# Attention, layer norms and a quantised linear layer on one core: values weighted in two turns per group, layer norm outputs on GpSimd

## The chip, the cores and the metric

The kernel runs on one core of a Trainium2 chip. The metric is device time in microseconds (us) of one execution. The kernel runs over all 8 batches in one launch. The engines of the core are TensorE (PE in the profile, PEld for its weight loads), VectorE (DVE), ScalarE (ACT), GpSimd (POOL) and SyncE (SP), which issues nearly all transfers.

## The reference

The input x is 8 batches x 512 tokens x 128 channels, float32. One block is computed: causal attention with 16 heads of 8 channels, a residual and a layer norm, then a linear layer whose inputs and weights are rounded to a 6-bit grid per block of 32 channels, another residual and another layer norm.

```python
q = concat([q_c, rope(q_e)]); k = concat([k_c, rope(k_e)])       # 8 channels a head
scores = where(causal, q @ k.T * DH**-0.5, -inf)
y = softmax(scores) @ v
x = layernorm(x + y @ Wc)                                          # x1 below
out = xd @ wd.T + bias          # xd, wd: x and weight rounded to the FP6 grid
x = layernorm(x + out)
def layernorm(x): return (x - mean(x)) / sqrt(var(x) + 1e-5)
```

## The kernel before

Everything is written out by hand with semaphores; there is no planner. The function `all_steps` runs `step(b)` for b = -1 to 8 on each engine. A step has four groups g of four heads each (16 heads), and a group has 11 slots s. Each engine walks the same table of (b, g, s) and does, in a fixed order, what belongs to it in that slot. Three stages of the attention run side by side, shifted by groups; n = 4b + g numbers the groups.

- Group n + 2 gets its **query scores** (L575, masked by L579) in `sq_ps`: six tiles a group, two slots a tile, from which DVE takes the row maxima (`neg_max`, L897). `sq_ps` holds two tiles, so tile t + 2 is written once DVE has reduced tile t (`sq_taken`).
- The maxima of group n + 1 are cut into three bf16 parts by GpSimd in slot 0 (L1160, L1195, L1201), transposed by TensorE in slot 3 (L525), copied by ScalarE (L739) and laid into `q_stack` by a DMA, so that the next product subtracts them.
- Group n gets its **key scores** (L600), one tile a slot in slots 0 to 9, in the two buffers of `sk_ps`. ScalarE takes the exponential of each (L795) into `probs`. Key tile u waits until the exponential of tile u - 2 is through.
- GpSimd clears the part above the diagonal: L1210 in slots 4 and 8, the last two (L1219, L1223) in slot 1 of the next group.
- Group n - 1 is **weighted**: `weigh_values` (L608) multiplies `probs` by the values, four heads side by side in four column strips of TensorE, into `o_ps`. The table `turns` (L605) spreads this over slots 0, 3 and 6: key block 0 (512 queries), key block 1 (384), and key blocks 3 and 2 (128 and 256). `cleared` (L606) says how many clearings each turn waits for. Every second group ScalarE copies `o_ps` out (L789).

The rest of the layer is strewn over the same slots, and goes through one PSUM bank, `misc`, whose uses `misc_uses` lists. For the steady batches (b = 2 to 5) it matters where these stand:

- group 1, slots 5 to 9: output projection (L540), residual r1 (L950), its statistics (L820, L825), then on GpSimd in slot 9 `scale_and_shift(0)` (L1170): variance + epsilon (L1164), power -1/2 (L1167), minus the mean (L1173) and their product `shift` (L1177).
- group 2, slots 0 to 3: ScalarE makes `x1`, the output of the first layer norm, one block of 128 tokens a slot (L758). DVE needs it in slot 4 (`amax`, L959), slots 6 to 9 and group 3 hold the rounding on DVE (L962 to L1014).
- group 0, slots 6 to 9: residual r2 and its statistics, `scale_and_shift(1)`; group 1, slots 0 to 3: ScalarE makes `out_sb` (L747), which SyncE stores in group 2.
- group 2 on GpSimd, for b = 0 to 5, also the split of the rotary projections of batch b + 2: `c_parts` (slot 2, L1253), `e_sin` (slot 4, L1258), `e_rot` (slot 6, L1264), `e_rest` (slot 9, L1269). ScalarE waits for `e_rot` in slot 8 (`e_parts`, L772), in front of the exponential of that slot.

After the last step comes a tail for the last batch with lines of its own (L655 on), in which DVE makes the layer norm outputs.

## Time and profile before

| what | value |
|---|---|
| median of 3 runs | 414.56 us (412.45 to 417.53) |
| the profiled execution | 412.58 us |
| its span, first to last instruction | 411.1 us |
| outside the span | 1.5 us |
| mean granted TensorE clock | 0.936 of full speed |

The span is that of the instructions that the profiler recorded. The steady part repeats: `amax` (L959) starts at 158.88, 201.65, 244.41 and 287.16 us, one batch every 42.8 us. Times of day below are microseconds from the span's start, and lie in the batches with b = 3 and b = 4. Busy times of TensorE are modelled at their ends, since matmuls overlap; gaps are read from start to start.

### The profile page before, as it was taken

The numbers are of one execution on the slowest core, as the hardware profiler recorded it, in microseconds if no ns is written. First come the engines' busy times: TensorE is split into PE (matmuls) and PEld (weight loads), VectorE is DVE, ScalarE is ACT, GpSimd is POOL, SyncE is SP. The second block draws the span as 40 slices with busy tenths as digits, with TensorE's granted clock in tenths as the row PEclk, the third lists the DMA queues.
The fourth block names the chain that finished last, engine by engine and source line by source line (L and its number), as shares of the span: only waits on it lengthen the run. The fifth ranks groups of instructions, "written<-read, shape, count | busy, mean of one in ns | idle before, by whom it ended". The sixth has DMA issues, their size and how long they took to land.

```text
span 411.1 us, 8103 instructions
## 1 busy us (share of the span) xinstructions
PE 362.3 (88%) x2829; PEld 189.3 (46%) x2869; DVE 315.7 (77%) x541; ACT 250.5 (61%) x497; POOL 209.9 (51%) x394
## 2 busy tenths in 40 slices
PE   8815997999999999999999999999999999987642
PEld 5412443455544554455455544554455444542422
DVE  3665774667799878978897889788978798859485
ACT  1220174766786678667867786677777676768400
POOL 9700133534385648564856467645855435445313
PEclk9865598999999999999999999999999999999956
DMA  8278347513751365336532654267405710001000
GB/s 237 57 174 192 105 93 182 117 53 87 177 126 54 79 169 125 85 78 148 118 85 83 168 118 104 54 158 149 108 28 138 171 31 27 3 4 53 2 26 26
DMA packets 31704, 40.99 MB, mean 100 GB/s; under 512 B 4128, under 2 KB 28064, under 8 KB 29504
## 3 DMA queue, kind: packets, MB, share of 16 engines
q1 hardware_dynamic: 30832, 39.69, 40.2%
q10 hardware_dynamic: 832, 0.79, 0.8%
q8 instruction: 23, 0.38, 0.4%
q14 instruction: 17, 0.14, 0.1%
HBM read 25.40 MB, written 14.68 MB: 97 GB/s over the span
## 4 chain that ended last, share of the span: by engine, by line
PE 50%; DVE 29%; DMA 6%; issue 6%; ACT 5%; POOL 2%; ACTq 1%; SPq 0%; POOLq 0%; DVEq 0%
DVE neg_max L897 13%; PE o_ps L625 12%; PE sq_ps L575 12%; PE sk_ps L600 9%; PE sq_ps L579 4%; PE misc L517 4%; DMA q_stack<-maxT 3%; PE misc L549 2%; ACT x L758 2%; DMA k_rows<-e_parts 2%; ACT probs L795 1%; DVE r_even L1001 1%; PE misc L540 1%; DMA q_stack<-q_rows 1%; DVE amax L959 1%
## 5 line engine op out<-in xcount | busy, mean ns | idle before, releaser
L897 DVE TENSOR_REDUCE neg_max<-sq_ps 128x2 f32<-128x1024 f32 (+2 forms) x192 | 195.2, 1038 | 57.8 <-PE sq_ps L579 56.6
L795 ACT ACTIVATE probs<-sk_ps 128x512 f32<-128x512 f32 x320 | 183.2, 595 | 66.2 <-PE sk_ps L600 62.1
L575 PE MATMUL sq_ps<-k_stack,q_stack 72*128 72x512 bf16 (+3 forms) x512 | 119.1, 313 | 10.5 <-DVE neg_max L897 6.1
L600 PE MATMUL sk_ps<-q_stack,k_stack 128*128 128x128 bf16 (+3 forms) x494 | 109.4, 299 | 9.2 <-ACT probs L795 5.5
L1210 POOL TENSOR_SCALAR_AFFINE_SELECT probs<-probs 128x512 f32<-128x512 f32 x64 | 45.3, 708 | 111.3 <-ACT probs L795 111.3
L625 PE MATMUL o_ps<-probs,v_aug 128*32 128x512 f32 (+3 forms) x1024 | 89.3, 445 | 1.3 <-POOL probs L1210 0.2
L575 PEld LDWEIGHTS sq_ps<-k_stack,q_stack 72*128 72x128 bf16 x512 | 46.9, 100 | 74.0 <-issue 29.4
L579 PE MATMUL sq_ps<-neg_mask,ident_bf 128*128 128x128 bf16 (+2 forms) x330 | 80.2, 243 | 0.0
L600 PEld LDWEIGHTS sk_ps<-q_stack,k_stack 128*128 128x128 bf16 x512 | 42.4, 97 | 49.6 <-ACT probs L795 18.8
L579 PEld LDWEIGHTS sq_ps<-neg_mask,ident_bf 128*128 128x128 bf16 x352 | 35.6, 101 | 5.6 <-issue 0.3
L625 PEld LDWEIGHTS o_ps<-probs,v_aug 128*32 128x32 f32 x1024 | 22.4, 108 | 26.3 <-issue 20.5
L1160 POOL TENSOR_SCALAR max_parts<-neg_max 128x16 bf16<-128x16 f32 x32 | 6.6, 205 | 53.4 <-DVE neg_max L897 53.4
L739 ACT ACTIVATE maxT<-misc 48x128 bf16<-48x128 bf16 x32 | 8.6, 267 | 22.8 <-PE misc L525 22.8
L1219 POOL TENSOR_SCALAR_AFFINE_SELECT probs<-probs 128x512 f32<-128x512 f32 x32 | 20.5, 640 | 0.7 <-ACT probs L795 0.7
L1223 POOL TENSOR_SCALAR_AFFINE_SELECT probs<-probs 128x512 f32<-128x512 f32 x32 | 20.7, 648 | 0.0
L517 PE MATMUL misc<-xT,w_cer 128*128 128x512 f32 x36 | 19.4, 620 | 0.0
L747 ACT ACTIVATE out_sb<-r,shift,rstd 128x128 f32<-128x128 f32 x28 | 13.4, 488 | 8.0 <-POOL shift L1177 8.0
L758 ACT ACTIVATE x<-r,shift,rstd 128x128 f32<-128x128 f32 x28 | 13.6, 486 | 4.5 <-POOL shift L1177 4.5
L1167 POOL TENSOR_TENSOR rstd<-var_eps,neg_half 128x4 f32<-128x4 f32 x14 | 14.2, 1017 | 1.2
L820 DVE BATCH_NORM_STATS2 stats<-r 128x6 f32<-128x128 f32 x56 | 12.2, 281 | 0.5
L789 ACT ACTIVATE o_sb<-o_ps 128x512 f32<-128x512 f32 x16 | 9.6, 597 | 4.9 <-PE o_ps L625 4.2
L525 PEld LDWEIGHTS misc<-ident_bf,max_parts 128*48 128x48 bf16 x32 | 3.2, 99 | 19.6 <-issue 19.6
(158 smaller groups left out, 404.5 us busy)
## 6 DMA issues: line engine op xcount, KB each, us to landing
k_stack<-k_rows SPq DMA_DIRECT2D x15, 576.0 KB
q_stack<-q_rows SPq DMA_DIRECT2D x45, 192.0 KB
k_rows<-c_parts SPq DMA_DIRECT2D x24, 192.0 KB, 3.3
k_rows<-e_parts SPq DMA_DIRECT2D x21, 192.0 KB, 3.2
xT<-in_xT_dram SPq DMA_DIRECT2D x8, 256.0 KB, 2.7
x_res<-in_x_dram SPq DMA_DIRECT2D x8, 256.0 KB, 3.0
out_dram<-out_sb SPq DMA_DIRECT2D x7, 256.0 KB, 3.7
probs<-in_downT_dram SPq DMA_DIRECT2D x3, 512.0 KB, 5.9
```

What stands on the lines that cost most here:

```text
L517: mm = pe.matmul(misc[:], w_cer[:, kind, :], xT[par][:], start=True, stop=True)
L575: pe.matmul(bank[:, i * width:(i + 1) * width], q[0:STACK, h, qb * P:(qb + 1) * P], k[0:STACK, h, 0:width], start=(i == 0), stop=False, sk ...
L579: mm = pe.matmul(diag, ident_bf[:], neg_mask[:, 0:nh, :], start=False, stop=True, skip_group_check=True)
L600: mm = pe.matmul(ps_t[:, col:col + T - kb * P], k[:, h, kb * P:(kb + 1) * P], q[:, h, kb * P:T], start=True, stop=True, skip_group_check=True)
L625: mm = pe.matmul(o_ps[VW * j:VW * (j + 1), q0:q1], v_aug[par][:, kb, HG * g + j, :], p_t, start=(s == 0 and g % 2 == 0), stop=(s == 6 and ...
L758: ins = nc.scalar.activation(x1[:, t, :], r1[:, t, :], ACT.Identity, bias=shift[0][:, t:t + 1], scale=rstd[0][:, t:t + 1])
L795: nc.scalar.activation(probs[g % 2][:, s // 2, half:half + T], sk_ps[s % 2][:], ACT.Exp, scale=SCALE).then_inc(exp_ready, 1)
L897: nc.vector.tensor_reduce(dst, src, AX.X, ALU.max, negate=True).then_inc(sq_taken, 1)
L1167: nc.gpsimd.tensor_tensor(rstd[i][:], var_eps[i][:], neg_half[:], ALU.pow) \
L1210: nc.gpsimd.affine_select(out=d, in_=d, compare_op=ALU.is_ge, fill=0.0, base=0, pattern=[[0, 2], [0, 2], [1, P]], channel_multiplier=-1) \
L1219: nc.gpsimd.affine_select(out=d, in_=d, compare_op=ALU.is_ge, fill=0.0, base=0, pattern=[[0, HG], [1, P]], channel_multiplier=-1) \
L1223: nc.gpsimd.affine_select(out=d, in_=d, compare_op=ALU.is_ge, fill=0.0, base=0, pattern=[[0, HG], [1, P]], channel_multiplier=-1) \
```

## The change

Two edits. First, `turns` has two entries instead of three: key blocks 0 and 1 are weighted together in slot 0, and slot 3 has no turn. The same 16 matmuls are issued in the same order among themselves, and the flags `start` and `stop` follow the key block instead of the slot. Second, the outputs of both layer norms are made by GpSimd in the form (x - mean) * rstd, four instructions of 128 tokens x 128 channels each (`normalise`), behind one another: `out_sb` in slot 3 of group 1, `x1` in slot 0 of group 2. ScalarE's eight instructions a batch, and the two small GpSimd ones that made `shift`, are gone. `e_rest` moves from slot 9 of group 2 to slot 1 of group 3.

```diff
-            turns = {0: [(0, 0, 512)], 3: [(1, 128, 512)], 6: [(3, 384, 512), (2, 256, 512)]}
-            cleared = {0: 2, 3: 2, 6: 4}
+            turns = {0: [(0, 0, 512), (1, 128, 512)], 6: [(3, 384, 512), (2, 256, 512)]}
+            cleared = {0: 2, 6: 4}
...
-                if s == 0:
+                if s == min(turns):
...
-                                       p_t, start=(s == 0 and g % 2 == 0), stop=(s == 6 and g % 2 == 1),
+                                       p_t, start=(kb == 0 and g % 2 == 0), stop=(kb == 2 and g % 2 == 1),
...
-                        if g == 1 and s < TB and is_batch(b - 2):
-
-                            t = s
-                            if t == 0:
-                                act.wait_ge(shift_ready[1], b - 1)
-                                act.wait_ge(out_free, b - 1)
-                            ins = nc.scalar.activation(out_sb[:, t, :], r2[:, t, :], ACT.Identity,
-                                                       bias=shift[1][:, t:t + 1], scale=rstd[1][:, t:t + 1])
-                            if t == TB - 1:
-                                ins.then_inc(out_ready, 1)
-                        if g == 2 and s < TB and is_inner(b - 1):
-
-                            t = s
-                            if t == 0:
-                                act.wait_ge(shift_ready[0], b)
-                                reached(act, t_q_ready, b - 1)
-                                reached(act, x1b_ready, b - 1)
-                            ins = nc.scalar.activation(x1[:, t, :], r1[:, t, :], ACT.Identity,
-                                                       bias=shift[0][:, t:t + 1], scale=rstd[0][:, t:t + 1])
-                            if t == TB - 1:
-                                ins.then_inc(x1_ready, 1)
...
-            def scale_and_shift(i, count):
-
-                reciprocal_std(i, count)
-                nc.gpsimd.tensor_scalar(neg_mean[i][:], mean_var[i][:, :, 0], -1.0, 0.0,
-                                        ALU.mult, ALU.add).then_inc(neg_mean_ready[i], 1)
-                pool.wait_ge(neg_mean_ready[i], count)
+            def normalise(i, dst, src, count, ready):
+
                 pool.wait_ge(ln_rstd[i], count)
-                nc.gpsimd.tensor_tensor(shift[i][:], neg_mean[i][:], rstd[i][:], ALU.mult) \
-                  .then_inc(shift_ready[i], 1)
+                for t in range(TB):
+                    ins = nc.gpsimd.tensor_scalar(dst[:, t, :], src[:, t, :], mean_var[i][:, t, 0:1],
+                                                  rstd[i][:, t:t + 1], ALU.subtract, ALU.mult)
+                ins.then_inc(ready, 1)
...
-                            scale_and_shift(1, b - 1)
+                            reciprocal_std(1, f + 1)
+                        if (g, s) == (1, 3) and is_batch(b - 2):
+                            pool.wait_ge(out_free, b - 1)
+                            normalise(1, out_sb, r2, b - 1, out_ready)
...
-                            scale_and_shift(0, b)
+                            reciprocal_std(0, b)
+                        if (g, s) == (2, 0) and is_inner(b - 1):
+                            reached(pool, t_q_ready, b - 1)
+                            normalise(0, x1, r1, b, x1_ready)
...
-                            if (g, s) == (2, 9):
+                            if (g, s) == (3, 1):
                                 pool.wait_ge(e_hi_ready, cnt)
```

On TensorE, from slot 0 to slot 3 of group 2, there stood before:

```order
L600 MATMUL sk_ps<-q_stack,k_stack 128x512
L625 MATMUL o_ps<-probs,v_aug 32x512 x4
L575 MATMUL sq_ps<-k_stack,q_stack 128x512
L579 MATMUL sq_ps<-neg_mask,ident_bf 128x128
L575 MATMUL sq_ps<-k_stack,q_stack 128x512
L579 MATMUL sq_ps<-neg_mask,ident_bf 128x128
L600 MATMUL sk_ps<-q_stack,k_stack 128x384
L600 MATMUL sk_ps<-q_stack,k_stack 128x128
L517 MATMUL misc<-xT,w_cer 128x512
```

And there stands now (line numbers are four lower):

```order
L596 MATMUL sk_ps<-q_stack,k_stack 128x512
L621 MATMUL o_ps<-probs,v_aug 32x512 x4
L621 MATMUL o_ps<-probs,v_aug 32x384 x4
L571 MATMUL sq_ps<-k_stack,q_stack 128x512
L575 MATMUL sq_ps<-neg_mask,ident_bf 128x128
L571 MATMUL sq_ps<-k_stack,q_stack 128x512
L575 MATMUL sq_ps<-neg_mask,ident_bf 128x128
L596 MATMUL sk_ps<-q_stack,k_stack 128x384
L596 MATMUL sk_ps<-q_stack,k_stack 128x128
L513 MATMUL misc<-xT,w_cer 128x512
```

The four matmuls of 384 queries stood in slot 3, just ahead of the transposition of the maxima (L525 MATMUL misc); now they stand ahead of the first query tile.

On GpSimd, from slot 0 to slot 9 of group 2, there stood before:

```order
L1201 TENSOR_TENSOR max_parts<-max_rest,max_parts 128x16
L1219 AFFINE_SELECT probs<-probs 128x4x128
L1223 AFFINE_SELECT probs<-probs 128x4x128
L1253 TENSOR_TENSOR c_parts<-c_rest,c_parts 128x512
L1210 AFFINE_SELECT probs<-probs 128x4x128
L1258 TENSOR_TENSOR e_sin<-r_sb,rotary_sb 128x512
L1264 TENSOR_TENSOR e_rot<-e_cos,e_sin 128x512
L1210 AFFINE_SELECT probs<-probs 128x4x128
L1269 TENSOR_TENSOR e_rest<-e_rot,e_parts 128x512
```

And there stands now, to slot 8:

```order
L1174 TENSOR_TENSOR max_parts<-max_rest,max_parts 128x16
L1149 TENSOR_SCALAR x<-r,mean_var,rstd 128x128 x4
L1192 AFFINE_SELECT probs<-probs 128x4x128
L1196 AFFINE_SELECT probs<-probs 128x4x128
L1232 TENSOR_TENSOR c_parts<-c_rest,c_parts 128x512
L1183 AFFINE_SELECT probs<-probs 128x4x128
L1237 TENSOR_TENSOR e_sin<-r_sb,rotary_sb 128x512
L1243 TENSOR_TENSOR e_rot<-e_cos,e_sin 128x512
L1183 AFFINE_SELECT probs<-probs 128x4x128
```

Four instructions now stand ahead of the whole chain that ends in `e_rot`. On GpSimd in group 3 there stands now:

```order
L1174 TENSOR_TENSOR max_parts<-max_rest,max_parts 128x16
L1192 AFFINE_SELECT probs<-probs 128x4x128
L1196 AFFINE_SELECT probs<-probs 128x4x128
L1248 TENSOR_TENSOR e_rest<-e_rot,e_parts 128x512
L1183 AFFINE_SELECT probs<-probs 128x4x128 x2
```

`e_rest` is now behind the two clearings of slot 1 instead of ahead of the maxima of slot 0.

## Rows read from the trace of the kernel before

**Rows 1.** The page, part 1: busy us (share) xinstructions of each engine

```profile
PE 362.3 (88%) x2829; PEld 189.3 (46%) x2869; DVE 315.7 (77%) x541; ACT 250.5 (61%) x497; POOL 209.9 (51%) x394
```

**Rows 2.** Windows of two batches: us, busy (x) PE, PEld, DVE, ACT, POOL

```profile
158.88:201.65 42.77, 41.53 (x346) 22.02 (x350) 36.65 (x62) 31.56 (x64) 26.10 (x48) 1.00 0.48 112
201.65:244.41 42.76, 41.52 (x346) 22.01 (x350) 36.64 (x62) 31.56 (x64) 26.09 (x48) 1.00 0.48 114
```

**Rows 3.** Waits: engine line <- releaser: us in total, times, longest

```profile
ACT probs L795 <- PE sk_ps L600: 62.1, 86, 5.1
DVE neg_max L897 <- PE sq_ps L579: 56.6, 59, 4.3
```

**Rows 4.** Timeline of DVE: start us, us, instruction [idle before <-releaser]

```profile
201.65 0.69 DVE L959 TENSOR_REDUCE amax<-x 128x16 f32<-128x512 f32 x1 [0.25 <-ACT x L758]
202.37 0.57 DVE L962 TENSOR_SCALAR mx_scale<-amax 128x16 f32<-128x16 f32 x1
...
209.90 1.22 DVE L897 TENSOR_REDUCE neg_max<-sq_ps 128x2 f32<-128x1024 f32 x1
...
219.58 2.28 DVE L897 TENSOR_REDUCE neg_max<-sq_ps 128x2 f32<-128x1024 f32 x2 [1.12 <-PE sq_ps L579]
```

**Rows 5.** Timeline of TensorE, group 1 of a batch

```profile
228.91 1.07 PE L625 MATMUL o_ps<-probs,v_aug 128*32 128x512 f32 x8
229.91 0.39 PE L575 MATMUL sq_ps<-k_stack,q_stack 72*128 72x512 bf16 x1
...
230.47 0.38 PE L600 MATMUL sk_ps<-q_stack,k_stack 128*128 128x384 bf16 x2
230.69 0.60 PE L534 MATMUL misc<-ident,y 128*128 128x128 f32 x4
...
231.79 0.38 PE L600 MATMUL sk_ps<-q_stack,k_stack 128*128 128x384 bf16 x2
232.10 0.85 PE L625 MATMUL o_ps<-probs,v_aug 128*32 128x384 f32 x8
232.89 0.24 PE L525 MATMUL misc<-ident_bf,max_parts 128*48 128x128 bf16 x1
```

**Rows 6.** Timeline of TensorE, the turn in slot 6 of group 2

```profile
203.10 0.86 PE L625 MATMUL o_ps<-probs,v_aug 128*32 128x128 f32 x16
203.89 0.39 PE L575 MATMUL sq_ps<-k_stack,q_stack 72*128 72x512 bf16 x1
```

**Rows 7.** GpSimd by form: xcount | busy us, mean ns | idle before

```profile
L1298 POOL TENSOR_TENSOR x1b<-x,bias_sb 128x256 f32<-128x256 f32 x2 | 1.5, 778 | 7.8 <-DVE xq L1113 7.8
...
L1132 POOL TENSOR_SCALAR_AFFINE_SELECT ident<-ident 128x128 f32<-128x128 f32 x1 | 0.3, 292 | 0.2 <-POOL ident_bf L1129 0.2
L1128 POOL MEMSET ident<- 128x128 f32 x1 | 0.2, 204 | 0.3 <-POOLq L1342 0.3
```

**Rows 8.** ScalarE by form: the exponential, and one layer norm's output

```profile
L795 ACT ACTIVATE probs<-sk_ps 128x512 f32<-128x512 f32 x320 | 183.2, 595 | 66.2 <-PE sk_ps L600 62.1
L758 ACT ACTIVATE x<-r,shift,rstd 128x128 f32<-128x128 f32 x28 | 13.6, 486 | 4.5 <-POOL shift L1177 4.5
```

**Rows 9.** Timeline of GpSimd, group 2 of a batch

```profile
199.51 0.64 POOL L1219 TENSOR_SCALAR_AFFINE_SELECT probs<-probs 128x512 f32<-128x512 f32 x1
...
202.27 0.64 POOL L1210 TENSOR_SCALAR_AFFINE_SELECT probs<-probs 128x512 f32<-128x512 f32 x1 [0.40 <-ACT probs L795]
...
204.22 1.79 POOL L1264 TENSOR_TENSOR e_rot<-e_cos,e_sin 128x512 f32<-128x512 f32 x1
205.98 0.88 POOL L1210 TENSOR_SCALAR_AFFINE_SELECT probs<-probs 128x512 f32<-128x512 f32 x1
```

**Rows 10.** Timeline of ScalarE, slot 8 of group 2

```profile
206.05 0.63 ACT L772 ACTIVATE e_parts<-e_rot 128x512 bf16<-128x512 f32 x1 [0.58 <-POOL e_rot L1264]
```

**Rows 11.** Timeline of TensorE, slots 0 and 1 of group 3

```profile
207.31 0.38 PE L600 MATMUL sk_ps<-q_stack,k_stack 128*128 128x512 bf16 x1 [0.17 <-ACT probs L795]
...
209.12 0.22 PE L579 MATMUL sq_ps<-neg_mask,ident_bf 128*128 128x128 bf16 x1
```

More of the change, by code:

```diff
@@ L204, in build @@
         rstd = [sb(f"rstd{i}", [P, TB]) for i in range(2)]
-        neg_mean = [sb(f"neg_mean{i}", [P, TB]) for i in range(2)]
-        shift = [sb(f"shift{i}", [P, TB]) for i in range(2)]
         amax = sb("amax", [P, TB * NQ])
@@ L302, in build @@
         ln_rstd = [sem(f"ln{i}_rstd") for i in (1, 2)]
-        neg_mean_ready = [sem(f"ln{i}_neg_mean") for i in (1, 2)]
-        shift_ready = [sem(f"ln{i}_shift") for i in (1, 2)]
         x1_ready = sem("x1_ready")
@@ L625, in weigh_values @@
                         mm = pe.matmul(o_ps[VW * j:VW * (j + 1), q0:q1], v_aug[par][:, kb, HG * g + j, :],
-                                       p_t, start=(s == 0 and g % 2 == 0), stop=(s == 6 and g % 2 == 1),
+                                       p_t, start=(kb == 0 and g % 2 == 0), stop=(kb == 2 and g % 2 == 1),
                                        skip_group_check=True)
-                if s == 6:
+                if s == max(turns):
                     mm.then_inc(o_ready, 1)
```

## The prediction, made before the changed kernel ran

> **What bounds the kernel now.** I read the page first. TensorE is busy for 88% of the span, DVE for 77%, ScalarE and GpSimd for little more than half [rows 1]. The windows cut at `amax` show that the steady batches repeat: 42.76 us, of which TensorE is busy 41.5, DVE 36.6, ScalarE 31.6 and GpSimd 26.1 [rows 2]. The two long waits are ScalarE and DVE waiting for scores from TensorE [rows 3]. So TensorE sets the pace over much of the batch, but not over all of it. The timeline of DVE shows where it does not: from `amax` at 201.65, which waited 0.25 us for `x1`, no row of DVE has idle time ahead of it until 218.46, when it waits 1.12 us for TensorE [rows 4]. These 16.8 us (group 2 from slot 4 to the end of group 3) are DVE's, with the rounding and the maxima in one queue. The other 26 us (groups 0 and 1, and group 2 up to slot 3) are TensorE's. Each edit must be priced in the part in which it falls.
>
> **The change, part by part.**
>
> *A turn less.* In group 1 the turn over 512 queries takes 1.00 us from its first matmul to the next of another kind (228.91 to 229.91), that over 384 takes 0.79 (232.10 to 232.89) [rows 5], and the last turn, 128 + 256 queries in one go, also 0.79 (203.10 to 203.89) [rows 6]. 128 queries more cost 0.21, so 384 cost 0.63, and 0.16 of each turn is its end, paid once however many key blocks are in it. At its start, the two key matmuls in front of a turn need 0.31 (231.79 to 232.10), where in front of a transposition they need 0.22 (230.47 to 230.69) [rows 5]: 0.09 more. A merged turn therefore takes 1.63 and the kernel saves 0.25 us per group. The Trainium skill ("TensorEngine Tiling (Array Packing)", Key Properties) says that changing the tiling mode drains TensorE; by that rule the merge saves a drain in and out of the strips, and the trace agrees, its 0.16 + 0.09 being what such a change costs here.
>
> It counts where TensorE sets the pace: groups 0 and 1 of b = 2 to 7 (12 groups), the three weighted groups of b = 0 and the first two of b = 1 (5), and the one in step 8: 18 x 0.25 = 4.5 us. But slots 1 to 5 now have no turn between the key tiles, and ScalarE, at 0.595 us a tile [rows 8] behind two buffers, has to keep up with them. I take back 0.05 per group: 18 x 0.20 = **-3.6 us** (bounds -4.5, with nothing taken back, and -2.7, with 0.10 a group).
>
> *The same matmuls earlier.* In slot 0 all that is behind the turn comes 0.63 us later, the two query tiles of slots 0 to 3 with it. In group 2 this moves DVE's tile 1, and `amax` behind it in DVE's queue. In the run of before, `amax` had 0.25 us to spare behind tile 1, since it waited for `x1` [rows 4]. GpSimd has made `x1` by about 200.7 (below), so that wait goes, and what is late next is tile 1: 0.63 - 0.25 = 0.38 us for each of 7 batches: **+2.7 us** (bounds 0 and 4.4, all of 0.63).
>
> *The layer norm outputs.* ScalarE loses 8 instructions a batch, 28 in all for each norm, of 0.486 us [rows 8], 3.9 us a batch. ScalarE waited for TensorE (62.1 us [rows 3]), so I cost that gain at nothing but the wait of 0.40 us named next. GpSimd gains four instructions whose price no row shows. From below: filling 128 x 128 takes 0.204. Nearest: the clearing of 128 x 128, one input and one output, 0.292. From above: an addition over 128 x 256, two inputs and twice the size, 0.778 [rows 7]. I take 0.29, since the size and the number of tensors are the same: 4 x 0.29 = 1.17 us (bounds 0.82 and 3.11). The four that make `out_sb` stand where GpSimd waits for exponentials; they cost nothing there. The four that make `x1` stand ahead of a chain without a gap: from 199.51 over `c_parts`, a clearing and `e_sin` to the end of `e_rot` at 206.01, where the one wait was 0.40 us for ScalarE [rows 9], which is relieved of four instructions just there and no longer late. `e_rot` then ends 1.17 - 0.40 = 0.77 us later. ScalarE waits for it in slot 8, already 0.58 us before [rows 10], with the exponentials of slots 8 and 9 queued behind, and TensorE waits 0.17 us for the first of these before the key tile of group 3 at 207.31 [rows 11]. So TensorE enters group 3 0.77 us later. Tile 0 of group 3 was complete at 209.34 (its mask starts at 209.12 and takes 0.22 [rows 11]), and DVE took it at 209.90 [rows 4]. Now it is complete at 209.34 + 0.77 + 0.63 = 210.74, and DVE, 0.38 behind, wants it at 210.28: 0.46 us of loss in each batch in which GpSimd does both things (b = 1 to 5): 5 x 0.46 = **+2.3 us** (bounds 5 x 0.11 = 0.6 and 5 x 2.40 = 12.0). The last layer norm is made by DVE as before.
>
> *`e_rest`, and collisions.* A DVE instruction on 16 elements, `mx_scale`, takes 0.57 us and ends at 202.94 [rows 4], as the clearing of GpSimd that started before it does (202.91 [rows 9]). So some DVE instructions stand still while GpSimd works. `e_rest` moves from a place in which DVE mostly reduces out of PSUM to group 3, among five DVE instructions of the rounding. I take 0.2 us a batch, a third of such a stop: 5 x 0.2 = **+1.0 us** (bounds 0, and 3.2 for a stop like a whole clearing of 0.64).
>
> The sum is -3.6 + 2.7 + 2.3 + 1.0 = +2.4 us. Against the profiled execution, 412.58, that is 415.0. The median of the runs is 2.0 above the profiled one, so I predict 414.56 + 2.4 = 417.0 us.
>
> **The rivals.**
>
> *TensorE sets the pace everywhere.* If ScalarE's relief lets the scores come early, and DVE has room that its unbroken row of instructions hides (some of them stand still for GpSimd), each of 32 merged turns gives its 0.25 us and nothing else costs: -8.0, or 406.6 us. For it: TensorE is busy 41.5 of 42.76 us. Against it: the 16.8 us of DVE without a gap.
>
> *The GpSimd instruction is dear.* With 0.778 each, `e_rot` ends 3.11 - 0.40 = 2.71 later, ScalarE and TensorE stand in front of group 3 for that long, and the loss is 2.71 + 0.63 + 209.34 - 210.28 = 2.40 us a batch: -3.6 + 2.7 + 12.0 + 1.0 = +12.1, or 426.7 us. It decides over "slower by more than 2%" (8.3 us) from a loss of 1.64 a batch, that is from 0.59 us for one instruction. For it: it has two scalars from memory and two operations, and no row has both. Against it: small instructions with two operations are among the cheapest of GpSimd.
>
> *Collisions.* All that GpSimd does after slot 0 of group 2 is shifted against DVE. If in each of the 5 batches two DVE instructions of the rounding stop for the length of a clearing, 2 x 0.65 us, the term of collisions is 6.5 instead of 1.0: +7.9, or 422.5 us. The Trainium skill ("SBUF — State Buffer", Who interferes with whom) says that a DVE instruction with two SBUF inputs, or in a two-port mode, and a GpSimd instruction share one pair of ports, and whichever comes second waits for the whole of the other. It speaks against more work on GpSimd, and the trace agrees with it in `mx_scale`; by that rule the result would be this rival's. The new instructions themselves meet DVE only in reductions out of PSUM.
>
> *The merge saves nothing.* If the 0.25 us come with each set of strips and not with the turn, the first term is 0: +6.0, or 420.6 us. Against it: the last turn, two sets in one, costs no more than one set of 384.
>
> **How the numbers follow.** The sum gets 0.50, its own range 412 to 422 by its bounds without the dear instruction. TensorE-bound everywhere gets 0.20; in about a third of that it ends past -2%, with the profiled batches giving somewhat more than rows show: 0.07. The dear instruction gets 0.15, nearly all of it beyond +2%. Collisions get 0.10, half of it beyond. The merge without saving gets 0.05. From this: faster by over 2% 0.07, within 2% 0.72, slower by over 2% 0.21. Two per cent is about what a measurement of this kernel can tell from no change. The range, 408 to 427 us, leaves out the far end of the first rival and what lies beyond 0.778.
>
> **What would show it.** In the changed profile: the merged turn at 1.63 us from start to start; the GpSimd instruction near 0.29; `amax` waiting for nothing, directly behind tile 1; ScalarE's wait for `e_rot` in slot 8 near 1 us, and DVE idle ahead of tile 0 of group 3 by about 0.5; a batch of 43.2 us instead of 42.76 for b = 2 to 5, and shorter ones without `e_rot` at the end. I am wrong if DVE shows no idle time in group 3 and the batch is under 42.5 us, or if the new instruction is over 0.59.

## The result and the profile after

| | before | after |
|---|---|---|
| median | 414.13 us (412.45 to 417.53, 4 runs) | 433.57 us (431.36 to 436.99, 4 runs) |
| ratio, 95% interval | | 1.0466 (1.037 to 1.0562) |
| profiled execution, its span | 412.58, 411.1 us | 436.99, 435.5 us |

The changed kernel is slower, by 19.4 us between the medians. 417.0 was predicted, with 427 as the upper end of the range. The profiled execution is the slowest of the four of after, so lengths inside the profile count here, not its total. The ratios, here and below, leave out executions in a second, slower state and compare the rest, so they can differ from the quotient of the medians.

The page, part 1 (engine, busy us, share, instructions) and three groups of part 5; the last number of each group is the mean of one instruction in ns, ahead of what it waited for:

```profile
PE 372.9 (86%) x2869; PEld 194.3 (45%) x2869; DVE 319.9 (73%) x541; ACT 225.4 (52%) x441; POOL 244.8 (56%) x422
...
L770 ACT ACTIVATE probs<-sk_ps 128x512 f32<-128x512 f32 x320 | 182.3, 596 | 115.4 <-PE sk_ps L596 112.2
...
L1149 POOL TENSOR_SCALAR out_sb<-r,mean_var,rstd 128x128 f32<-128x128 f32 x28 | 22.0, 797 | 0.2 <-POOL rstd L1142 0.2
L1149 POOL TENSOR_SCALAR x<-r,mean_var,rstd 128x128 f32<-128x128 f32 x28 | 22.0, 797 | 0.0
```

ScalarE lost 25 us of work [rows 1] and gained 50 us of waiting for scores, 62.1 to 112.2 [rows 3]. GpSimd gained 35 us, and the new instruction takes 797 ns, not 292 [rows 7]. TensorE's share falls by two points; its 372.9 us hold turns at a lower clock (below) and 40 matmul records that the trace of before lacks.

A group runs from the start of the turn in slot 0 to that of the next. The windows of groups 2, 3, 0 and 1 (us; busy PE, PEld, DVE, ACT, POOL; granted clock) of before, which [rows 2] sums up, and of after:

```profile
196.88:207.62 10.74, 10.30 (x83) 4.89 (x83) 9.30 (x13) 9.20 (x20) 9.13 (x15) 1.00 0.61 132
207.62:217.82 10.20, 9.76 (x84) 4.97 (x84) 10.17 (x16) 7.05 (x15) 5.28 (x10) 1.00 0.31 84
217.82:228.91 11.09, 10.94 (x94) 6.27 (x94) 8.50 (x18) 7.18 (x14) 7.13 (x14) 1.00 0.32 79
228.91:239.64 10.73, 10.52 (x89) 5.88 (x91) 8.67 (x20) 8.13 (x18) 4.55 (x12) 1.00 0.70 168
```

```profile
207.67:221.15 13.48, 10.20 (x84) 5.00 (x83) 10.96 (x14) 7.69 (x16) 11.10 (x16) 1.00 0.47 108
221.15:231.66 10.51, 9.81 (x85) 5.04 (x85) 9.61 (x15) 6.89 (x15) 5.91 (x10) 1.00 0.22 69
231.66:242.85 11.19, 11.02 (x95) 6.37 (x94) 8.50 (x18) 6.86 (x13) 6.84 (x12) 1.00 0.29 74
242.85:253.69 10.84, 10.66 (x91) 5.98 (x91) 8.67 (x20) 6.60 (x14) 7.30 (x14) 1.00 0.71 171
```

A batch takes 46.02 us instead of 42.76: +2.74 in group 2, +0.31 in group 3, +0.10 in group 0, +0.11 in group 1. In group 2 TensorE's busy time is unchanged and the gaps grew from 0.4 to 3.3 us. No group got shorter, though a turn is gone from each.

**Group 2.** GpSimd, DVE, ScalarE and TensorE in the same stretch (start us, us, instruction, idle before):

```profile
210.34 3.15 POOL L1149 TENSOR_SCALAR x<-r,mean_var,rstd 128x128 f32<-128x128 f32 x4
213.44 0.65 POOL L1192 TENSOR_SCALAR_AFFINE_SELECT probs<-probs 128x512 f32<-128x512 f32 x1
...
216.38 1.70 POOL L1237 TENSOR_TENSOR e_sin<-r_sb,rotary_sb 128x512 f32<-128x512 f32 x1
218.16 1.39 POOL L1243 TENSOR_TENSOR e_rot<-e_cos,e_sin 128x512 f32<-128x512 f32 x1
...
213.52 0.69 DVE L934 TENSOR_REDUCE amax<-x 128x16 f32<-128x512 f32 x1 [0.69 <-POOL x L1149]
...
223.55 1.23 DVE L872 TENSOR_REDUCE neg_max<-sq_ps 128x2 f32<-128x1024 f32 x1 [0.87 <-PE sq_ps L575]
...
219.58 0.63 ACT L747 ACTIVATE e_parts<-e_rot 128x512 bf16<-128x512 f32 x1 [2.47 <-POOL e_rot L1243]
...
214.74 0.86 PE L621 MATMUL o_ps<-probs,v_aug 128*32 128x128 f32 x16 [0.90 <-POOL probs L1196]
...
220.84 0.38 PE L596 MATMUL sk_ps<-q_stack,k_stack 128*128 128x512 bf16 x1 [1.64 <-ACT probs L770]
221.15 1.71 PE L621 MATMUL o_ps<-probs,v_aug 128*32 128x512 f32 x16
222.79 0.39 PE L571 MATMUL sq_ps<-k_stack,q_stack 72*128 72x512 bf16 x1
```

Read it downwards. The four instructions hold GpSimd for 3.1 us. The clearings behind them (the last, L1196, ends at 214.69) hold the turn in slot 6 for 0.90 us. `e_rot` ends at 219.55; ScalarE has waited 2.47 us for it (0.58 before [rows 10]), the exponential is queued behind `e_parts`, and TensorE waits 1.64 us for that one where it waited 0.17 [rows 11]. DVE waits for `x1` at `amax`, and again at the first tile of group 3. Counted from the start of the group, `e_rot` ends at 11.88 us (219.55 less 207.67) instead of 9.13 (206.01 [rows 9] less 196.88): 2.75 later, the 3.15 of the four instructions less the 0.40 of the wait ahead of a clearing [rows 9], which is gone.

In b = 6 and 7 GpSimd makes `x1` but no `e_rot`, and group 2 is longer all the same, by 0.95 and 1.64 us. The turn in slot 6 waits for the clearings there too:

```profile
353.73 0.86 PE L621 MATMUL o_ps<-probs,v_aug 128*32 128x128 f32 x16 [1.08 <-POOL probs L1196]
396.35 1.51 PE L621 MATMUL o_ps<-probs,v_aug 128*32 128x128 f32 x16 [1.64 <-POOL probs L1196]
```

DVE is also busy for longer: 37.74 us a batch (10.96 + 9.61 + 8.50 + 8.67 in the windows above) instead of 36.64, with the same instructions. Part of it lies in group 2, where `pow` takes 1.37 us instead of 0.74 while GpSimd makes `e_rot`; the first line is before, the second after:

```profile
206.39 0.74 DVE L976 TENSOR_SCALAR pow<-pow 128x512 f32<-128x512 f32 x1
218.46 1.37 DVE L951 TENSOR_SCALAR pow<-pow 128x512 f32<-128x512 f32 x1
```

Since DVE waits 0.87 us for TensorE behind it, this isn't shown to cost time.

**Groups 0 and 1.** TensorE and ScalarE in group 1, slots 0 to 4:

```profile
242.85 1.71 PE L621 MATMUL o_ps<-probs,v_aug 128*32 128x512 f32 x16
244.50 0.39 PE L571 MATMUL sq_ps<-k_stack,q_stack 72*128 72x512 bf16 x1
...
246.38 0.38 PE L596 MATMUL sk_ps<-q_stack,k_stack 128*128 128x384 bf16 x2
246.71 0.23 PE L521 MATMUL misc<-ident_bf,max_parts 128*48 128x128 bf16 x1
247.11 0.39 PE L596 MATMUL sk_ps<-q_stack,k_stack 128*128 128x512 bf16 x1 [0.18 <-ACT probs L770]
...
245.48 0.60 ACT L770 ACTIVATE probs<-sk_ps 128x512 f32<-128x512 f32 x1 [1.92 <-PE sk_ps L596]
245.97 0.59 ACT L756 ACTIVATE yT<-misc 128x512 f32<-128x512 f32 x1
246.45 1.09 ACT L770 ACTIVATE probs<-sk_ps 128x512 f32<-128x512 f32 x2
```

The merged turn takes 1.65 us (242.85 to 244.50; 1.64 in group 3 above), where the two took 1.00 + 0.79 [rows 5]: -0.14. The key matmuls ahead of the transposition of the maxima need 0.33 until it starts (246.38 to 246.71), no less than they needed ahead of a turn, 0.31: +0.02. From the transposition to the next key tile it takes 0.40 (246.71 to 247.11), where it took 0.17 (232.89 [rows 5] to 233.06): +0.23, of which the profile puts 0.18 on ScalarE. The sum is +0.11, the growth of the group. ScalarE's rows say why the key tile waits: ScalarE waited 1.92 us while the turn ran, and then has an exponential, a copy and two more exponentials to make in a row. The first of the two ends at about 247.0, just ahead of the key tile.

The copy of `yT` ends at 246.56, just ahead of the transposition too, but it isn't needed to explain the 0.33. In group 3 nothing of `misc` was read in the 2.6 us ahead of the transposition, and it takes as long, 0.32 (224.42 to 224.74), while the key tile behind it comes after 0.17 again:

```profile
224.42 0.39 PE L596 MATMUL sk_ps<-q_stack,k_stack 128*128 128x384 bf16 x2
224.74 0.24 PE L521 MATMUL misc<-ident_bf,max_parts 128*48 128x128 bf16 x1
224.91 0.39 PE L596 MATMUL sk_ps<-q_stack,k_stack 128*128 128x512 bf16 x1
```

So this transposition, whose weights are 48 columns wide, starts as late behind the key matmuls as a turn does.

**The granted clock.** Windows of a turn and of the gap ahead of it, in b = 2 and in b = 3 (the clock is the number behind the last bracket):

```profile
174.03:176.94 2.91, 2.91 (x17) 0.58 (x16) 1.50 (x5) 0.63 (x2) 2.17 (x6) 0.55 0.21 62
221.15:222.79 1.64, 1.64 (x18) 0.42 (x17) 1.50 (x5) 0.63 (x2) 0.94 (x3) 1.00 0.38 113
172.00:173.72 1.72, 0.08 (x2) 0.03 (x1) 1.72 (x3) 1.26 (x3) 1.21 (x2) 1.00 0.95 196
219.20:220.84 1.64, 0.00 (x2) 0.03 (x1) 1.64 (x3) 1.26 (x3) 1.13 (x2) 1.00 0.94 194
```

Both turns follow on a stretch of some 1.6 us in which TensorE did next to nothing. Behind one of them the granted clock fell to 0.55, near the lower level (1.2 GHz), and the turn took 2.91 us instead of 1.64. In the steady part of this execution (b = 1 to 5) the clock falls in four places, at 123, 174, 266 and 314 us, each 3 to 4 us long except the first, which lasts 7. Before has no fall in these batches. In b = 2 and 5 group 3 is 11.62 us instead of 10.51, in b = 4 groups 2 and 3 are 0.90 longer together: a fall costs about 1 us.

### The profile page after: what moved, and what is told of

Same layout as the page of the kernel before. It is cut to its first block, busy times and chain, and to the rows that moved or that the text cites. A ratio compares the mean times of both kernels' runs of the same rounds, so it can differ in the third digit from the quotient of the medians.

```text
span 435.5 us, 8101 instructions
## 1 busy us (share of the span) xinstructions
PE 372.9 (86%) x2869; PEld 194.3 (45%) x2869; DVE 319.9 (73%) x541; ACT 225.4 (52%) x441; POOL 244.8 (56%) x422
## 4 chain that ended last, share of the span: by engine, by line
PE 51%; DVE 21%; ACT 9%; POOL 8%; DMA 6%; issue 4%; ACTq 0%; SPq 0%; POOLq 0%; DVEq 0%
PE o_ps L621 15%; PE sq_ps L571 11%; DVE neg_max L872 11%; PE sk_ps L596 9%; ACT probs L770 6%; PE sq_ps L575 4%; PE misc L513 3%; DMA q_stack<-maxT 3%; POOL e_sin L1237 2%; PE misc L545 2%; DMA k_rows<-e_parts 1%; PE misc L536 1%; POOL e_rot L1243 1%; PE misc L525 1%; POOL c_parts L1232 1%
## 5 line engine op out<-in xcount | busy, mean ns | idle before, releaser
L770 ACT ACTIVATE probs<-sk_ps 128x512 f32<-128x512 f32 x320 | 182.3, 596 | 115.4 <-PE sk_ps L596 112.2
L596 PE MATMUL sk_ps<-q_stack,k_stack 128*128 128x512 bf16 (+3 forms) x512 | 117.9, 305 | 17.2 <-ACT probs L770 11.5
L1183 POOL TENSOR_SCALAR_AFFINE_SELECT probs<-probs 128x512 f32<-128x512 f32 x64 | 42.3, 660 | 95.1 <-ACT probs L770 94.9
L575 PE MATMUL sq_ps<-neg_mask,ident_bf 128*128 128x128 bf16 (+2 forms) x352 | 89.3, 254 | 0.0
L621 PEld LDWEIGHTS o_ps<-probs,v_aug 128*32 128x32 f32 x1024 | 26.7, 113 | 48.6 <-issue 36.6
L1149 POOL TENSOR_SCALAR out_sb<-r,mean_var,rstd 128x128 f32<-128x128 f32 x28 | 22.0, 797 | 0.2 <-POOL rstd L1142 0.2
L1149 POOL TENSOR_SCALAR x<-r,mean_var,rstd 128x128 f32<-128x128 f32 x28 | 22.0, 797 | 0.0
L1192 POOL TENSOR_SCALAR_AFFINE_SELECT probs<-probs 128x512 f32<-128x512 f32 x32 | 20.6, 643 | 0.8 <-ACT probs L770 0.8
L1196 POOL TENSOR_SCALAR_AFFINE_SELECT probs<-probs 128x512 f32<-128x512 f32 x32 | 20.8, 651 | 0.0
L513 PE MATMUL misc<-xT,w_cer 128*128 128x512 f32 x36 | 19.4, 620 | 0.0
L1135 POOL TENSOR_SCALAR max_parts<-max_rest 128x16 bf16<-128x16 f32 x32 | 8.4, 262 | 6.3 <-POOL max_rest L1168 6.3
```

The lines of the kernel that those rows point to most:

```text
L513: mm = pe.matmul(misc[:], w_cer[:, kind, :], xT[par][:], start=True, stop=True)
L575: mm = pe.matmul(diag, ident_bf[:], neg_mask[:, 0:nh, :], start=False, stop=True, skip_group_check=True)
L596: mm = pe.matmul(ps_t[:, col:col + T - kb * P], k[:, h, kb * P:(kb + 1) * P], q[:, h, kb * P:T], start=True, stop=True, skip_group_check=True)
L621: mm = pe.matmul(o_ps[VW * j:VW * (j + 1), q0:q1], v_aug[par][:, kb, HG * g + j, :], p_t, start=(kb == 0 and g % 2 == 0), stop=(kb == 2 an ...
L770: nc.scalar.activation(probs[g % 2][:, s // 2, half:half + T], sk_ps[s % 2][:], ACT.Exp, scale=SCALE).then_inc(exp_ready, 1)
L1135: return nc.gpsimd.tensor_scalar(dst, src, 1.0, 0.0, ALU.mult, ALU.add)
```

## The experiments

Lengths of groups 0, 1, 2 and 3 in the steady batches, worked out from the starts of the turns in slot 0 (of several equal batches, one; where the clock fell, the batch without):

| kernel | group 0 | 1 | 2 | 3 | clock falls, b = 1 to 5 | median, and of before beside it | ratio (95%) |
|---|---|---|---|---|---|---|---|
| before | 11.09 | 10.73 | 10.73 | 10.21 | 0 | | |
| changed | 11.19 | 10.84 | 13.48 | 10.51 | 4 | 433.57 / 414.13 | 1.0466 (1.037 to 1.0562) |
| turns only | 11.19 | 11.21 | 11.38 | 10.22 | 0 | 420.76 / 412.73 | 1.0221 (1.0158 to 1.0284) |
| norms only | 11.09 | 10.73 | 13.47 | 9.92 | 1 | 432.26 / 412.73 | 1.0519 (1.0438 to 1.0599) |
| x1 back | 11.19 | 10.84 | 11.38 | 10.75 | 0 | 421.10 / 412.73 | 1.0236 (1.0151 to 1.0321) |
| constants | 11.19 | 10.83 | 12.79 | 10.51 | 1 | 427.66 / 412.73 | 1.0395 (1.0338 to 1.0453) |
| out back | 11.20 | 11.21 | 13.46 | 10.51 | 3 | 436.84 / 412.56 | 1.0557 (1.0497 to 1.0617) |
| rest alone | 11.08 | 10.73 | 10.73 | 10.75 | 0 | 415.05 / 412.56 | 1.0055 (1.0016 to 1.0095) |
| late merge | 11.17 | 11.22 | 10.90 | 11.40 | 0 | 425.12 / 412.56 | 1.0275 (1.023 to 1.0319) |
| out on GpSimd | 11.08 | 10.73 | 10.73 | 10.20 | 0 | 412.31 / 412.56 | 0.9993 (0.9947 to 1.0039) |
| filled wait | 11.19 | 10.84 | 13.48 | 10.51 | 0 | 431.72 / 414.30 | 1.0464 (1.0339 to 1.0588) |
| rest back | 11.19 | 10.84 | 13.47 | 9.98 | 2 | 432.05 / 414.30 | 1.0481 (1.0361 to 1.0602) |
| two wide | 11.19 | 10.84 | 12.43 | 10.51 | 2 | 424.80 / 414.30 | 1.0323 (1.0225 to 1.042) |
| one operation | 11.19 | 10.84 | 12.31 | 10.51 | 3 | 423.71 / 414.30 | 1.0281 (1.0189 to 1.0373) |

The lengths come from one profile each but agree within 0.04 us over the batches without a fall, so they separate what the medians cannot. One batch of rest back is an exception: its groups 1 and 2 take 11.35 and 12.94 us, with nearly the usual sum.

**Turns only.** Before, with the merged table and its flags; the norms stay on ScalarE.

```diff
-            turns = {0: [(0, 0, 512)], 3: [(1, 128, 512)], 6: [(3, 384, 512), (2, 256, 512)]}
-            cleared = {0: 2, 3: 2, 6: 4}
+            turns = {0: [(0, 0, 512), (1, 128, 512)], 6: [(3, 384, 512), (2, 256, 512)]}
+            cleared = {0: 2, 6: 4}
```

> The kernel before with the merged turn alone; both layer norms stay on ScalarE. Theory A (the 0.797 us GpSimd instruction on the way to e_rot is the main cost, the merge gives nothing because ScalarE starves behind the long turn): groups 0 and 1 take 0.1 us longer each, group 2 up to 0.6, so +3 to +6 us, 417 to 420; ScalarE waits for e_rot as before (about 0.6). Theory B (the merge is the main cost): at least +10 us. The prediction's own term for the merge: -3.6, with 4.4 for the later x1: +1 us.

Measured: +8.0 us, and no group is shorter. Group 1 is 0.48 longer, group 2 0.65. TensorE in group 1:

```profile
238.19 0.38 PE L600 MATMUL sk_ps<-q_stack,k_stack 128*128 128x384 bf16 x2
238.89 0.22 PE L525 MATMUL misc<-ident_bf,max_parts 128*48 128x128 bf16 x1 [0.32 <-ACT yT L781]
239.28 0.39 PE L600 MATMUL sk_ps<-q_stack,k_stack 128*128 128x512 bf16 x1 [0.18 <-ACT probs L795]
```

The transposition waits until ScalarE has copied `yT` out of `misc`, and ScalarE is late because it also makes `out_sb` in these slots. With the turn of 384 in slot 3 both had 0.79 us more [rows 5]. The merge by itself costs time.

**Norms only.** The changed kernel with the three turns of before.

```diff
-            turns = {0: [(0, 0, 512), (1, 128, 512)], 6: [(3, 384, 512), (2, 256, 512)]}
-            cleared = {0: 2, 6: 4}
+            turns = {0: [(0, 0, 512)], 3: [(1, 128, 512)], 6: [(3, 384, 512), (2, 256, 512)]}
+            cleared = {0: 2, 3: 2, 6: 4}
```

> The changed kernel with three turns again; norms on GpSimd and e_rest moved. Theory A: e_rot ends 4 x 0.797 - 0.40 = 2.8 us later in group 2 of five batches, less the 0.56 us that DVE had in front of tile 0 and the x1 wait: +2.2 to +2.6 us a batch, +11 to +14 us, 425 to 428. Theory B: within 4 us of the kernel before.

Measured: +19.5 us, as much as the whole change. Group 2 is 13.47, as with both edits, so there the merge is hidden behind GpSimd. Each edit alone is slower, and together they cost less than their sum (27.5): group 2 pays for one only (0.65 us in five batches), and a part of the merge's damage in group 1 is paid back (0.37 in six, by out back below). That is 5.5 of the 8.1 us; the rest is within the intervals.

**x1 back.** The changed kernel, `x1` made by ScalarE in slots 0 to 3 of group 2 as before (and `scale_and_shift(0)` with it).

```diff
-                        if (g, s) == (2, 0) and is_inner(b - 1):
-                            reached(pool, t_q_ready, b - 1)
-                            normalise(0, x1, r1, b, x1_ready)
...
+                        if g == 2 and s < TB and is_inner(b - 1):
...
+                            ins = nc.scalar.activation(x1[:, t, :], r1[:, t, :], ACT.Identity,
+                                                       bias=shift[0][:, t:t + 1], scale=rstd[0][:, t:t + 1])
```

> The changed kernel with x1 made by ScalarE again (out_sb stays on GpSimd, turns stay merged). Theory A: the loss in group 2 goes, and what is left is that of the merged turn: 417 to 421 us, a batch of 43.2 to 43.8. Theory B: above 428 us.

Measured: 421.1, and group 2 back from 13.48 to 11.38. The four instructions of `x1` are the cause of 2.10 us in group 2; the other 0.65 us there is the merge. Group 3 is 0.24 longer than in the changed kernel; that DVE catches up during the long wait would explain it, which no run tests.

**Constants.** The changed kernel with constants for mean and rstd; both layer norms are left out ((x - 0.125) * 1.5 in their place).

```diff
-                    ins = nc.gpsimd.tensor_scalar(dst[:, t, :], src[:, t, :], mean_var[i][:, t, 0:1],
-                                                  rstd[i][:, t:t + 1], ALU.subtract, ALU.mult)
+                    ins = nc.gpsimd.tensor_scalar(dst[:, t, :], src[:, t, :], 0.125,
+                                                  1.5, ALU.subtract, ALU.mult)
```

> The changed kernel with constants in place of the mean and the reciprocal deviation in GpSimd's eight instructions a batch, so both layer norms are left out (x - 0.125) * 1.5 in their place. Theory A1 (the two scalars read from memory make the instruction dear): it takes about 0.29 us, and the time falls to 417 to 421. Theory A2 (two operations on 128 float32 are dear in themselves): it stays near 0.8 us and the time within 1% of the changed kernel.

Measured, in the view of GpSimd by form:

```profile
L1149 POOL TENSOR_SCALAR x<-r 128x128 f32<-128x128 f32 x28 | 17.4, 647 | 0.0
```

0.15 of the 0.797 us is the two scalars read from memory; most of the instruction is not, and neither theory had its length. Group 2 is 0.69 shorter for 4 x 0.15 = 0.60 us less work.

**Out back.** The changed kernel with `out_sb` made by ScalarE again.

```diff
-                        if (g, s) == (1, 3) and is_batch(b - 2):
-                            pool.wait_ge(out_free, b - 1)
-                            normalise(1, out_sb, r2, b - 1, out_ready)
...
+                        if g == 1 and s < TB and is_batch(b - 2):
...
+                            ins = nc.scalar.activation(out_sb[:, t, :], r2[:, t, :], ACT.Identity,
+                                                       bias=shift[1][:, t:t + 1], scale=rstd[1][:, t:t + 1])
```

> The changed kernel with out_sb made by ScalarE again (x1 stays on GpSimd, turns merged). If out_sb on GpSimd costs nothing, since it stands where GpSimd waits for exponentials, and only relieves ScalarE behind the merged turn of group 1: group 1 goes from 10.84 to about 11.2 us, +2 us, 434 to 437. If its 3.2 us on GpSimd cost time: below 430.

Measured: group 1 is 11.21 again, as in turns only, and the ratio is 1.0557. Moving `out_sb` is thus worth 0.37 us a batch, but only beside the merge.

**Rest alone.** Before, with `e_rest` in slot 1 of group 3.

```diff
-                            if (g, s) == (2, 9):
+                            if (g, s) == (3, 1):
                                 pool.wait_ge(e_hi_ready, cnt)
```

> The kernel before with e_rest moved to slot 1 of group 3, nothing else. The prediction's term: it stops DVE in the rounding by 0.2 us a batch, +1 us. Theory M (it costs only behind a merged turn, since with three turns group 3 took 9.92 us with e_rest there): 0. Theory C (collisions cost as much as group 3 of the run with x1 back shows, 10.75 against 10.21): +0.5 us a batch, +3 us.

Measured: group 3 is 0.54 longer, the rest unchanged. Rows of DVE and GpSimd there:

```profile
170.99 0.77 DVE L1005 SCALAR_TENSOR_TENSOR r_odd<-pow,r_odd 128x512 f32<-128x512 f32 x1
171.68 1.12 DVE L1009 SCALAR_TENSOR_TENSOR r_even<-pow,r_even 128x512 f32<-128x512 f32 x1
...
169.63 1.58 POOL L1269 TENSOR_TENSOR e_rest<-e_rot,e_parts 128x512 f32<-128x512 f32 x1
171.17 1.09 POOL L1210 TENSOR_SCALAR_AFFINE_SELECT probs<-probs 128x512 f32<-128x512 f32 x1
```

And the same DVE instruction before:

```profile
170.69 0.68 DVE L1009 SCALAR_TENSOR_TENSOR r_even<-pow,r_even 128x512 f32<-128x512 f32 x1
```

Of the 0.54 us, 0.53 is in these two instructions (0.77 + 1.12 against 0.68 + 0.68), which run beside these two of GpSimd. `e_rest` itself is longer as well (1.58 against 1.32 before). The Trainium skill ("SBUF — State Buffer", Who interferes with whom) says that a DVE instruction with two inputs in SBUF competes with a GpSimd instruction that reads SBUF; the trace agrees.

**Late merge.** Before, with key block 1 weighted in slot 6, together with 3 and 2, and with the flags of the change: also two turns, but the later one is merged.

```diff
-            turns = {0: [(0, 0, 512)], 3: [(1, 128, 512)], 6: [(3, 384, 512), (2, 256, 512)]}
-            cleared = {0: 2, 3: 2, 6: 4}
+            turns = {0: [(0, 0, 512)], 6: [(1, 128, 512), (3, 384, 512), (2, 256, 512)]}
+            cleared = {0: 2, 6: 4}
```

> The kernel before with key block 1 weighted in slot 6 with blocks 3 and 2: slot 0 keeps its 1.00 us, slot 6 takes 1.42. If a long turn starves ScalarE and DVE wherever it stands: groups 0 and 1 not below 11.09 and 10.73 us, groups 2 and 3 up to 0.4 longer, 413 to 419. If only slot 0 is the wrong place: each turn removed gives 0.15 to 0.25, 406 to 409.

Measured: slower still (1.0275). The turn is right in size:

```profile
230.44 1.50 PE L625 MATMUL o_ps<-probs,v_aug 128*32 128x384 f32 x24
231.88 0.39 PE L575 MATMUL sq_ps<-k_stack,q_stack 72*128 72x512 bf16 x1
```

1.44 us for two turns of 0.79: 0.14 saved, the same as in slot 0. But the loss only moves: group 1 is 0.49 longer (slot 3 has no turn here either, and the transposition waits 0.32 us for the copy of `yT` again), DVE waits 0.41 us for TensorE in group 2, and group 3 becomes 11.40. In both places tried, the longer turn delays what stands behind it.

**Out on GpSimd.** Before, with only `out_sb` made by GpSimd (diff as in out back, reversed).

> The kernel before with out_sb alone moved to GpSimd; three turns, x1 on ScalarE, e_rest where it was. GpSimd is idle there and TensorE sets the pace of group 1: within 1 us of the kernel before, group 1 at 10.73. If four more GpSimd instructions hurt anywhere: slower by 2 us or more.

Measured: no difference (0.9993, 0.9947 to 1.0039), no group differs. Four instructions of 0.8 us hide in GpSimd's idle time of group 1, and ScalarE's relief is worth nothing there.

**Filled wait.** The changed kernel; in slot 0 of group 3 of b = 1 to 5 TensorE runs seven idle matmuls into the free `o_ps` ahead of the key tile, which its turn then overwrites.

```diff
+                        if (g, s) == (3, 0) and is_batch(b) and 1 <= b <= 5:
+                            pe.wait_ge(o_taken, 2 * b + 1)
+                            for _ in range(7):
+                                pe.matmul(o_ps[:], ident_bf[:],
+                                          ident_bf[:].unsqueeze(1).to_broadcast([P, T // P, P]),
+                                          start=True, stop=True, skip_group_check=True)
```

> The changed kernel with seven spare bf16 matmuls (identity times identity, into o_ps, overwritten by the turn that follows) ahead of the first key tile of group 3 in b = 1 to 5, where TensorE stands still for 1.64 us. Theory K (that wait lets the granted clock fall to 1.2 GHz, in some batches, and the merged turn then takes 2.9 us instead of 1.64): no fall in the steady part, group 3 at 10.5 us in all batches, 3 to 5 us less than the changed kernel, 429 to 431. Theory W (only the wait itself costs): no change, or up to 1 us slower.

Measured: every steady batch has the lengths of after without a fall, and the clock falls nowhere in the profiled steady part. From the first turn to the last it takes 344.3 us, against 352.1 in after and 327.0 before. But the median, 431.72 (428.88 to 436.94), can't be told from the changed kernel's. One profile without a fall fits falls that need TensorE to stand still in this place, but does not show it: norms only has five such waits of 1.64 us, and a fall behind one of them. How much of the median is theirs is open.

**Rest back.** The changed kernel with `e_rest` in slot 9 of group 2 (diff as in rest alone, reversed).

> The changed kernel with e_rest in slot 9 of group 2 again. Its move alone cost 0.54 us a batch. If that holds here too: 2 to 3 us less than the changed kernel. If e_rest, which now follows a late e_rot, holds up the maxima of slot 0 of group 3 and with them nothing: the same gain. If it holds up a DVE or TensorE instruction there: no gain.

Measured: group 3 is 9.98 instead of 10.51, the same 0.53; as a time it drowns in the spread (1.0481, 1.0361 to 1.0602).

**Two wide.** The changed kernel with two instructions of two inputs over 128 x 512 instead of four of one input over 128 x 128.

```diff
-                for t in range(TB):
-                    ins = nc.gpsimd.tensor_scalar(dst[:, t, :], src[:, t, :], mean_var[i][:, t, 0:1],
-                                                  rstd[i][:, t:t + 1], ALU.subtract, ALU.mult)
+                nc.gpsimd.tensor_tensor(dst[:, :, :], src[:, :, :],
+                                        mean_var[i][:, :, 0:1].to_broadcast([P, TB, C]), ALU.subtract)
...
+                nc.gpsimd.tensor_tensor(dst[:, :, :], dst[:, :, :],
+                                        rstd[i][:, :].unsqueeze(2).to_broadcast([P, TB, C]), ALU.mult)
```

> The changed kernel with each layer norm output made by two GpSimd instructions over 128 x 512 with two inputs each (minus the mean, times the reciprocal deviation, both spread over the channels) in place of four of 128 x 128 with two scalars. By the row of x1b (1.33 us for the same form) 2.7 us in place of 3.2: e_rot 0.4 us earlier, and the wait of TensorE at 1.2 instead of 1.64 us: 2 to 5 us less than the changed kernel, 428 to 432. If the instruction's length does not decide: no change.

Measured:

```profile
L1149 POOL TENSOR_TENSOR x<-r,mean_var 128x512 f32<-128x512 f32 x7 | 7.3, 1042 | 0.0
L1153 POOL TENSOR_TENSOR x<-x,rstd 128x512 f32<-128x512 f32 x7 | 7.3, 1038 | 0.5
```

The same values in 2.2 us instead of 3.15, and group 2 is 1.05 shorter: a time of 424.80 against 414.30. The time came as expected, but not by the wait that was named: TensorE still waits 1.64 us ahead of group 3. What is gone is its wait for the clearings ahead of the turn in slot 6, 0.90 in the changed kernel. The row ahead of group 3:

```profile
215.12 0.38 PE L597 MATMUL sk_ps<-q_stack,k_stack 128*128 128x512 bf16 x1 [1.64 <-ACT probs L771]
```

**One operation.** The changed kernel with x - 0.125 alone; both layer norms are left out.

```diff
-                    ins = nc.gpsimd.tensor_scalar(dst[:, t, :], src[:, t, :], mean_var[i][:, t, 0:1],
-                                                  rstd[i][:, t:t + 1], ALU.subtract, ALU.mult)
+                    ins = nc.gpsimd.tensor_scalar(dst[:, t, :], src[:, t, :], 0.125, None, ALU.subtract)
```

> The changed kernel with GpSimd's eight instructions reduced to one subtraction of a constant; both layer norms are left out (x - 0.125 in their place). It tells what the second operation costs: with constants and two operations the instruction took 0.647 us. If the second operation is what is dear: 0.3 us, and e_rot 1.4 us earlier than with constants, 419 to 422. If any such instruction on 128 x 128 is dear: 0.6 us, time as with constants, 427.

Measured:

```profile
L1149 POOL TENSOR_SCALAR x<-r 128x128 f32<-128x128 f32 x28 | 14.1, 529 | 0.0
```

Group 2 is 12.31. With 0.797, 0.647 and 0.529 us for one instruction it is 13.48, 12.79 and 12.31: 1.09 us of group for each us of GpSimd work (1.17 / (4 x 0.268)). Drawn on to the 0.29 us of the prediction, the line gives 11.3 us, the length that the merge alone already gives (11.38).

## Why the prediction was wrong

- **The GpSimd instruction: right mechanism, mis-sized term.** The chain was the one described: four instructions ahead of `e_rot`, ScalarE late in slot 8, TensorE late into group 3, DVE idle at its tile 0. The size taken, 0.29 from a clearing of 128 x 128 [rows 7], should have been 0.797. The choice went to the row with the same number of tensors, and an affine select is another operation than one with two scalars; even one operation with a constant takes 0.53. The upper bound, 0.778, was the better guide. So the loss in group 2, put at 0.46 us a batch and 2.3 in all, is 2.10 us a batch (x1 back), 10.5 us for b = 1 to 5. The rival of the dear instruction (426.7 us, with a chance of 0.15) had this term right: it put `e_rot` 2.71 us later, measured 2.75. That its whole price, 2.40 + 0.38 + 0.20 = 2.98 us a batch in groups 2 and 3, comes out so near the measured 3.05 is in part luck. With `x1` back group 2 loses 2.10, the merge alone costs it 0.65 and `e_rest` alone costs group 3 0.53; the sum is 3.28, and group 3 is 0.23 shorter than that.
- **`amax` waiting for nothing** fell with it: DVE waits 0.69 us for `x1` ahead of it. **Not foreseen:** the turn in slot 6 waits 0.90 us for the clearings that the four instructions push back. The prediction followed only the longest chain behind them, and so charged b = 1 to 5 alone; b = 6 and 7 lose 2.6 us more, the latter with a fall of the clock in it.
- **The merged turn saves 0.25 us: half right.** The turn takes 1.64 (predicted 1.63), and its end, 0.14 to 0.16, is saved. The 0.09 at its entry isn't: the transposition of the maxima, which takes the turn's place behind the key matmuls, starts 0.32 to 0.33 us after them too. The 0.22 of the prediction was read ahead of another transposition, that of `y` (L534 [rows 5]), with weights of 128 columns instead of 48. In turns only ScalarE's copy out of `misc` holds the transposition for 0.32 us on top. The Trainium skill ("TensorEngine Tiling (Array Packing)", Key Properties) says that a change of tiling mode drains TensorE; the trace bears that out in the 0.14 to 0.16 at the end of the turn, and no run here separates a price of the entry. What was taken back for ScalarE, 0.05, measures 0.23. Net +0.10 a group in place of -0.20; over the 18 groups +1.8 in place of -3.6 us. So the step "a merged turn saves 0.25" had its sign wrong through two terms, the entry and the clause "ScalarE has to keep up with them": while the long turn runs, ScalarE has nothing to do for 1.92 us, and then it is late with a copy and an exponential that TensorE needs.
- **The same matmuls earlier: 0.38 a batch, not tested as it was meant.** The 0.25 us of slack taken off was `amax` waiting for `x1` from ScalarE, which was to end with `x1` on GpSimd. With `x1` on ScalarE group 2 grows by 0.65 (turns only, x1 back), the whole 0.63 of the bound: DVE takes its tiles 0.65 later, and `x1` comes later as well, so that `amax` still waits 0.26 us for it. In the changed kernel `x1` comes later still, and the merge is hidden behind the wait for GpSimd (norms only has the same 13.47).
- **`e_rest` and collisions: 0.2 a batch, measured 0.54** (0.53 by taking it back). The mechanism was right, the third of a stop was a whole one.
- **ScalarE's relief costed at nothing: right** (out on GpSimd, 0.9993), with the exception that beside the merge it gives group 1 0.37 us back.
- **The other rivals.** TensorE setting the pace everywhere, -8.0, is excluded: the merge alone costs time. "The merge saves nothing" came closer than the forecast's own term, for another reason than the one given. Collisions were there: DVE is busy 1.10 us longer a batch (the rival had 1.30), but only the 0.53 to 0.54 behind `e_rest` are shown to cost time.
- **The clock was in no term.** It fell four times in b = 1 to 5 of the profiled execution, three of these at about 1 us each.

Where the time lies, in the profiled execution of after: group 2 over all batches, 17.6 us more than before from turn to turn (15.1 of it in b = 1 to 5, 2.6 in b = 6 and 7); group 3, 4.4; group 1, 2.5; group 0, 0.6; together the 25.1 us by which the stretch from the first turn to the last grew (327.0 to 352.1). The clock's part in b = 2 to 5 is 3.1 us of it (1.11 + 0.90 + 1.11); the first fall, in b = 1, can't be told from the waits around it. Of the 19.4 us between the medians, the chain in group 2 is by far the largest share: with `x1` back on ScalarE 8.4 are left.

No kernel of the study beats before: the best, out on GpSimd, equals it.

## What to carry to other kernels

Work moved to an engine with idle time is free only where that idle time is: the same four GpSimd instructions cost nothing in group 1 and 2.1 us in group 2 (13.48 against 11.38), because there a chain without a gap stands behind them. When the trace has no row of the operation itself, price it by the dear bound until it is measured, and follow every instruction queued behind it, not just the last. Take a gap from a row of the same form: a transposition with other weights was no guide to this one. A longer uninterrupted turn on the bounding engine can starve the engine that it feeds; here the wait that came back, 0.23 us, was more than the 0.14 that was saved.

## What the runs showed of the hardware

- GpSimd, one input, 128 x 128 float32: 0.797 us with two operations and two scalars from memory, 0.647 with two constants, 0.53 with one operation and one constant, against 0.292 for an affine select. With two inputs over 128 x 512 it is 1.04, so 0.26 per 128 x 128: here two wide instructions of two inputs were cheaper than four narrow ones with scalars.
- A turn of TensorE at a granted clock of 0.55 (near 1.2 GHz) takes 2.91 us, at 1.00 (2.4 GHz) 1.64. In after three falls came behind gaps of 1.6 to 1.7 us, but the gap at 219.20 was followed by a full clock. The seven kernels with falls in b = 1 to 5 all let TensorE stand still in group 2 of the steady batches, for 1.64 us at once (one operation for 1.27 in two of its batches, and the clock fell in both). Between 100 and 300 us the longest gap in before is 0.33 us, in turns only 0.58, in rest alone 0.86, in x1 back 0.88; late merge has a single one of 1.95, and no fall. What decides between gaps is open.
- DVE's `r_even` (L1009) takes 1.12 us beside GpSimd and 0.68 without it.
- Behind the two key matmuls a matmul with weights of 128 columns starts after 0.22 us (L534), one with 32 columns (the turn) after 0.31, one with 48 (the transposition of the maxima) after 0.32. That the width is the reason was not tested.
